# Expert attention: queries and keys four steps ahead, the bank copy between the exponents, the gating pieces spread over more steps, and the addition of the cosine and sine products on GpSimd

**Profile.** One profiled execution on the slowest core, in us unless ns is written; L12 is line 12 of the kernel. 1 busy time (PEld: TensorE's weight loads), 2 busy tenths in 40 slices (PEclk: granted clock), 3 DMA queues, 4 the chain that ended last, 5 costly groups with the idle time before them and its releaser, 6 DMA issues. The chain is left out here.

```text
span 3050.8 us, 61207 instructions
## 1 busy us (share of the span) xinstructions
PE 2807.0 (92%) x23617; PEld 1994.0 (65%) x23617; DVE 2524.1 (83%) x4174; ACT 1557.1 (51%) x3741; POOL 1389.8 (46%) x1537
## 2 busy tenths in 40 slices
PE   7999999997798888989998889899899999999998
PEld 5777777775455555555555555555688888888887
DVE  7888888885888888888888888888788788888886
ACT  6778777775344444444444444444434334343443
POOL 2444344342566666666666666666212222222222
PEclk9999999998899999999999999999999999999999
DMA  3111111110111111111111111113888878788782
GB/s 112 47 42 46 47 54 35 54 40 27 46 42 46 32 42 37 46 42 46 43 46 32 42 37 46 43 44 92 211 190 201 200 174 205 174 204 193 185 200 65
DMA packets 111265, 267.56 MB, mean 88 GB/s; under 512 B 18176, under 2 KB 63872, under 8 KB 94592
## 3 DMA queue, kind: packets, MB, share of 16 engines
q1 hardware_dynamic: 110976, 263.66, 33.9%
HBM read 211.16 MB, written 35.65 MB: 81 GB/s over the span
## 5 line engine op out<-in xcount | busy, mean ns | idle before, releaser
L111 PE MATMUL b_shared<-expert_weights,b_srcT 128*128 128x512 f16 (+1 forms) x3264 | 747.6, 378 | 71.7 <-DVE b_mixed L1097 68.2
L111 PE MATMUL c_acc<-output_weights,c_scaled 128*128 128x256 f16 x4096 | 677.8, 273 | 0.0
L111 PEld LDWEIGHTS b_shared<-expert_weights,b_srcT 128*128 128x128 f16 x3264 | 307.3, 98 | 427.7 <-DVE b_mixed L1097 91.3
L111 PE MATMUL c_acc<-expert_weights,c_scaled 128*128 128x256 f16 x2048 | 559.0, 273 | 6.2 <-DVE c_scaled L1631 6.2
L1245 ACT ACTIVATE b_probs<-b_pair,b_neg_max 128x256 f32<-128x256 f32 x512 | 238.7, 474 | 565.2 <-DVE b_neg_max L1104 565.2
L1743 ACT CAST c_scaled<-c_gated 128x1024 f16<-128x1024 f32 x256 | 259.1, 1012 | 498.2 <-DVE c_gated L1624 285.4
L935 POOL TENSOR_TENSOR b_partial<-b_mixed 128x512 f32<-128x512 f32 x256 | 349.2, 1364 | 302.4 <-DVE b_mixed L1097 291.4
L317 POOL TENSOR_SCALAR a_probs<-a_probs,a_inv_sum 128x256 f32<-128x256 f32 x512 | 256.4, 519 | 438.5 <-DVE a_inv_sum L380 438.5
L111 PEld LDWEIGHTS c_acc<-output_weights,c_scaled 128*128 128x128 f16 x4096 | 401.2, 98 | 48.6 <-issue 0.3
L1631 DVE TENSOR_TENSOR c_scaled<-c_gated,c_scaled 128x1024 f16<-128x1024 f32 x256 | 312.0, 1219 | 98.2 <-ACT c_scaled L1743 93.8
L1097 DVE TENSOR_TENSOR b_mixed<-b_shared,b_gate 128x512 f32<-128x512 f32 x512 | 348.0, 680 | 0.8 <-PE b_shared L111 0.8
(11 more groups left out here) (139 smaller groups left out, 5101.6 us busy)
## 6 DMA issues: line engine op xcount, KB each, us to landing
expert_weights<-gateT_scratch SPq DMA_DIRECT2D x256, 512.0 KB, 11.6
b_crossed<-b_plain SPq DMA_DIRECT2D x512, 32.0 KB, 2.0
headsT_scratch<-b_headsT SPq DMA_DIRECT2D x64, 256.0 KB, 2.8
expert_weights<-headsT_scratch SPq DMA_DIRECT2D x32, 512.0 KB, 11.3
a_raw_next<-in_b_weights SPq DMA_DIRECT2D x16, 656.0 KB, 4.0
b_raw_next<-in_c_wo SPq DMA_DIRECT2D x16, 512.0 KB, 4.0
a_x_in<-in_x SPq DMA_DIRECT2D x16, 256.0 KB, 3.0
a_ctx_raw<-in_ctxT SPq DMA_DIRECT2D x16, 256.0 KB, 4.2
```

The lines of the kernel that those rows point to most:

```text
L111: mm = nc.tensor.matmul(out, lhs(a), rhs(b), start=(first and n == 0), stop=(last and n == len(PASSES) - 1))
```

**Starting point.**

- time, median of 3 runs: 3053.68 us (3046.96 to 3054.3)
- profiled execution: 3052.62 us, its span 3050.8 us
- busy, whole span: PE 2807.0 (92%), DVE 2524.1 (83%), ACT 1557.1 (51%), POOL 1389.8 (46%)
- granted TensorE clock: 0.985 of full speed

**Reference program.**

```python
def _rope(x):                       # first 32 of 64 columns turned by position
    ...
    xr = concatenate([x1 * cos - x2 * sin, x1 * sin + x2 * cos], -1)
    return concatenate([xr, xp], -1)

def _gate(x, Wsel):
    s = sigmoid(einsum('bsd,hed->bhse', x, Wsel))
    _, idx = top_k(s, K)            # K = 2 of E = 8
    return s * one_hot(idx, E).sum(-2)

q = _rope(einsum('bsd,hdp->bhsp', x, Wq))
k = _rope(einsum('bsd,hdp->bhsp', x, Wk))
gv = _gate(x, Wsel_v)
v = einsum('bsd,bhse,hedp->bhsp', x, gv, Wv)
att = softmax(einsum('bhsp,bhtp->bhst', q, k) / sqrt(P))
o = einsum('bhst,bhtp->bhsp', att, v)
go = _gate(x, Wsel_o)
return einsum('bhsp,bhse,hepd->bsd', o, go, Wo)
```

**Patch.** Queries and keys are projected, copied and crossed four steps ahead and not three, and turned and split three ahead and not two. ScalarE copies their bank between the two pairs of exponents and not after them. GpSimd, and no longer VectorE, adds the sine product to the cosine product, right after it makes the former. The 17 gating pieces of the next sample are cut over steps 1 to 6 of a sample (before: 2 to 6). The loading, normalising and transposing of a coming sample's source moves to other steps, most of it earlier, and so do the rounding of the output weights and the gate logits. Left out of the diff below are the lines ahead of the loops, which start the first steps in the new order.

```diff
@@ -777,18 +777,18 @@
             i, s = g // PAIRS, g % PAIRS
             names = []
             if s == 0 and i + 1 < B:
-                names.append(("xT", i + 1, 0, 0))
-            if s == 1 and i + 1 < B:
                 names.append(("sel", i + 1, 0, 0))
             if s == 7:
                 names += [("gT", i, st, 0) for st in range(ST)]
+                if i + 2 < B:
+                    names.append(("xT", i + 2, 0, 0))
             return names
 
-        order = [("xT", 0, 0, 0), ("qk", 0, 0, 0), ("sel", 0, 0, 0), ("qk", 1, 0, 0), ("qk", 2, 0, 0)]
-        order += [("v", 0, k, st) for k in range(2) for st in range(ST)]
+        order = [("xT", 0, 0, 0), ("qk", 0, 0, 0), ("sel", 0, 0, 0)] + [("qk", n, 0, 0) for n in range(1, 4)]
+        order += [("v", 0, k, st) for k in range(2) for st in range(ST)] + [("xT", 1, 0, 0)]
         for g in range(STEPS):
             values_of = [("v", g + 1, k, st) for k in range(2) for st in range(ST)] if g + 1 < STEPS else []
-            ahead = [("qk", g + 3, 0, 0)] if g + 3 < STEPS else []
+            ahead = [("qk", g + 4, 0, 0)] if g + 4 < STEPS else []
             order += values_of[0:2] + ahead + values_of[2:4] + extra_jobs(g)
         number = {name: n for n, name in enumerate(order)}
         jobs_done = [sem(f"jobs_done{n}") for n in range(4)]
@@ -882,20 +882,22 @@
                 cross(g)
             load_next(0)
             store_src(0)
+            cross(2)
             store_src(1)
-            cross(2)
+            cross(3)
 
             for i in range(B):
                 store_heads_at = {2: 0, 4: 2, 6: 4}
                 for s in range(PAIRS):
-                    if s == 0 and 0 < i < B - 1:
-                        store_src(i + 1)
-                    if s == 1 and i + 2 < B:
-                        sp.wait_ge(src_stored[i % 2], 16 * (i // 2) + 16)
+                    if (i == 0 and s == 7) or (s == 1 and 0 < i < B - 2):
+                        store_src(i + 2)
+                    ahead = [n for n in ((2,) if PAIRS * i + s == 1 else (i + 3,) if s == 3 else ()) if n < B]
+                    for n in ahead:
+                        sp.wait_ge(src_stored[n % 2], 16 * (n // 2))
                         settle(sp, t)
-                        wait_done(sp, "xT", i, 0, 0)
+                        wait_done(sp, "xT", n - 2, 0, 0)
                         settle(sp, t)
-                        load_x(i + 2)
+                        load_x(n)
                     if s in store_heads_at:
                         store_heads(PAIRS * i + store_heads_at[s])
                     if s == 2:
@@ -904,8 +906,8 @@
                         sp.dma_start(low_dram[i, :, :], next_low[:]).then_inc(low_stored, 16)
                         if i + 1 < B:
                             load_next(i + 1)
-                    if PAIRS * i + s + 3 < STEPS:
-                        cross(PAIRS * i + s + 3)
+                    if PAIRS * i + s + 4 < STEPS:
+                        cross(PAIRS * i + s + 4)
                     if i == B - 1:
                         prefetch(s)
...
@@ -956,27 +958,40 @@
                 nc.gpsimd.tensor_tensor(crossed[:, g % 2], crossed[:, g % 2], sin_sb[:], ALU.mult)\
                     .then_inc(crossed_scaled, 1)
 
+            def across(g):
+
+                pool.wait_ge(crossed_scaled, g + 1)
+                wait_read(pool, "qk", g, 0, 0)
+                nc.gpsimd.tensor_tensor(turned[:, g % 2], turned[:, g % 2], crossed[:, g % 2], ALU.add).then_inc(rotated, 1)
...
             for g in range(STEPS):
                 i, s = g // PAIRS, g % PAIRS
                 sum_experts(g)
-                if g + 2 < STEPS:
-                    scale_crossed(g + 2)
+                if g + 3 < STEPS:
+                    scale_crossed(g + 3)
+                    across(g + 3)
                 values_low(g)
                 if g + 1 < STEPS:
                     sum_halves(g + 1, 0)
-                if s == 2 and i + 2 < B:
+                if s == 0 and 0 < i < B - 2:
                     rstd_of(i + 2)
+                if g == 5:
+                    rstd_of(2)
                 if g + 1 < STEPS:
                     sum_halves(g + 1, 1)
 
@@ -1060,14 +1075,10 @@
             def along(g):
 
                 dve.wait_ge(copied, g + 1)
+                if g >= 2:
+                    dve.wait_ge(qk_split, g - 1)
                 b = number["qk", g, 0, 0] % 4
                 nc.vector.tensor_tensor(turned[:, g % 2], shared[b][:], cos_sb[:], ALU.mult).then_inc(jobs_free[b], 1)
-
-            def across(g):
-
-                dve.wait_ge(crossed_scaled, g + 1)
-                wait_read(dve, "qk", g, 0, 0)
-                nc.vector.tensor_tensor(turned[:, g % 2], turned[:, g % 2], crossed[:, g % 2], ALU.add).then_inc(rotated, 1)
...
-            GATES_AT = {2: range(0, 3), 3: range(3, 7), 4: range(7, 12), 5: range(12, 15), 6: range(15, GATE_STEPS)}
+            qk_low(2)
+
+            GATES_AT = {1: range(0, 4), 2: range(4, 6), 3: range(6, 8), 4: range(8, 11), 5: range(11, 14),
+                        6: range(14, GATE_STEPS)}
 
             def between(g, place):
 
@@ -1153,20 +1166,24 @@
                 more = i + 1 < B
                 if s == 7 and place == 0:
                     scale_gates(i)
-                if i == 0 and s < 3:
-                    make_gates(0, (1,), range(6 * s + 2 * place, min(6 * s + 2 * place + 2, GATE_STEPS)))
+                if s == 0 and place == 0 and more:
+                    x_low(i + 1)
+                if g == 0:
+                    make_gates(0, (1,), range(6 * place, min(6 * place + 6, GATE_STEPS)))
                 if place < 2:
                     return
-                if s == 0 and more:
-                    x_low(i + 1)
-                if s == 1:
+                if s == 0:
+                    if 0 < i < B - 2:
+                        normalise(i + 2)
                     next_low_part(i)
-                    if i + 2 < B:
-                        moments_of(i + 2)
                 if s in GATES_AT and more:
                     make_gates(i + 1, (0, 1), GATES_AT[s])
-                if s == 7 and i + 2 < B:
-                    normalise(i + 2)
+                if g == 4:
+                    moments_of(2)
+                if g == 6:
+                    normalise(2)
+                if s == 7 and i + 3 < B:
+                    moments_of(i + 3)
 
             for g in range(STEPS):
                 ahead = g + 1 < STEPS
@@ -1175,17 +1192,15 @@
                     row_max(g + 1)
                     mix(g + 1, 0, 0)
                 between(g, 0)
-                if g + 2 < STEPS:
-                    across(g + 2)
                 if ahead:
                     mix(g + 1, 0, 1)
-                if g + 3 < STEPS:
-                    along(g + 3)
+                if g + 4 < STEPS:
+                    along(g + 4)
                 if ahead:
                     mix(g + 1, 1, 0)
                 between(g, 1)
-                if g + 2 < STEPS:
-                    qk_low(g + 2)
+                if g + 3 < STEPS:
+                    qk_low(g + 3)
                 if ahead:
                     mix(g + 1, 1, 1)
                 between(g, 2)
...
+            def round_next(i):
+                act.wait_ge(next_loaded, 16 * i + 16)
+                nc.scalar.activation(next_high[:, i, :], raw_next[:], ACT.Copy, scale=WS).then_inc(next_rounded, 1)
...
             for g in range(STEPS):
                 i, s = g // PAIRS, g % PAIRS
@@ -1286,15 +1309,14 @@
                 if g + 1 < STEPS:
                     exponent(g + 1, 0)
                 values_high(g)
+                if g + 4 < STEPS:
+                    copy_qk(g + 4)
                 if g + 1 < STEPS:
                     exponent(g + 1, 1)
-                if g + 2 < STEPS:
-                    qk_high_part(g + 2)
                 if g + 3 < STEPS:
-                    copy_qk(g + 3)
-                if s == 0:
-                    act.wait_ge(next_loaded, 16 * i + 16)
-                    nc.scalar.activation(next_high[:, i, :], raw_next[:], ACT.Copy, scale=WS).then_inc(next_rounded, 1)
+                    qk_high_part(g + 3)
+                if s == 7 and i + 1 < B:
+                    round_next(i + 1)
                 for name in extra_jobs(g):
                     read_extra(*name)
                 read_heads(g)
...
             for g in range(STEPS):
                 turn_probs(g)
@@ -1415,8 +1439,8 @@
                     scores(g + 1)
                     values(g + 1, 0, 0)
                     values(g + 1, 0, 1)
-                if g + 3 < STEPS:
-                    project_qk(g + 3)
+                if g + 4 < STEPS:
+                    project_qk(g + 4)
                 if g + 1 < STEPS:
                     values(g + 1, 1, 0)
                     values(g + 1, 1, 1)
```

More of the change, by code:

```diff
@@ L964, in _ @@
             scale_crossed(0)
+            across(0)
             scale_crossed(1)
+            across(1)
+            rstd_of(1)
```

(25 more changed lines are left out.)

**After the run.** The edit saved 3.2% of the run time.

| | before | after |
|---|---|---|
| time, median of 4 runs | 3051.4 us | 2952.99 us (2950.59 to 2954.17) |
| ratio to before | | 0.9678, 95% interval 0.9661 to 0.9694 |
| span of the profiled execution | 3050.8 us | 2951.3 us |
| from the first weighing of values to the last (128 steps) | 792.70 to 2164.76, 1372.1 us | 804.13 to 2062.88, 1258.8 us |
| from the last weighing to the end | 886.0 us | 888.4 us |

The kernel is 98 us faster. In the traces the 128 steps, counted from the first weighing of values to the last, are 113.3 us shorter; 11.4 us of that are given back ahead of the first weighing and 2.4 us behind the last.

What follows compares the result with a forecast made beforehand. VectorE set the pace of the 128 expert attention steps; relieved, TensorE's floor was 75.8 us per eight steps. Taking 79.5 us, 7.3 us less, times 16 samples, saved 116 us: predicted 2,937 us, range 2,895 to 3,000.

Steps and rivals of the forecast that it cites:

- the forecast 116 us: Whole kernel: eight steps 7.3 us shorter, times 16 samples, giving about 2,937 us; faster was given 0.93.
- the addition's 0.69 us a step: Expert attention steps: moving the addition to GpSimd takes 0.69 us a step off VectorE.
- VectorE's need: Expert attention steps: VectorE's work falls from about 9.3 to 8.6 us a step, below TensorE's 9.16.
- most of VectorE's wait for the copy, 1.17 us a step: Before the cosine product: the earlier copy should remove most of VectorE's 1.17 us wait a step.
- The cut of the 17 gating pieces: Steps of a sample: spreading the gating pieces keeps most steps near VectorE's mean of 8.6 us.
- The 79.5 us forecast for eight steps: Eight expert attention steps: 79.5 us, 7.3 us less, with allowance for heavy steps and GpSimd's longer chain.
- TensorE's least time for a sample, 75.8 us: Eight steps on TensorE: 73.3 us of light steps plus about 2.5 us for gate logits and transposes.
- The feared slow side: Expert attention: GpSimd becomes slowest at 11 us a step, value halves come late, time near 3,080 us; slower 0.04.
- 8.2 was forecast: GpSimd in the steps: about 6.9 us a step plus an addition of some 1.3 us, 8.2 us.

**Why the time fell by 98 us and not by the forecast 116 us, and which of its reasons held.**

**The main cause is the place of ScalarE's copy of the queries and keys.** The forecast counted on it beside the addition taken off VectorE and the new cut of the gating pieces; taking the addition off gave nothing, and the new cut only made up for what the rest of the change costs. Moving only that copy, from behind both pairs of exponents to between them, took the kernel before to 2952.06 us, a ratio of 0.969 (0.967 to 0.971); the whole change measured 2952.99 us, 0.9678 (0.9661 to 0.9694). With only that move undone the changed kernel took 3064.71 us, longer than the 3048.83 us of the kernel before. The chain is seen in one step of the kernel before, VectorE and ScalarE by the timeline (start, length, engine; the idle time before in brackets):

```profile
1411.03 1.21 DVE L1104 TENSOR_REDUCE b_neg_max<-b_pair 128x4 f32<-128x1024 f32 x1
...
1412.28 0.47 ACT L1245 ACTIVATE b_probs<-b_pair,b_neg_max 128x256 f32<-128x256 f32 x1 [2.42 <-DVE b_neg_max L1104]
...
1413.21 0.69 DVE L1070 TENSOR_TENSOR b_turned<-b_turned,b_crossed 128x512 f32<-128x512 f32 x1 [0.37 <-POOL b_crossed L956]
...
1414.39 0.62 ACT L1217 CAST b_qkT<-b_turned 128x512 f16<-128x512 f32 x1
...
1414.90 0.60 ACT L1210 COPY b_plain<-b_shared 128x512 f32<-128x512 f32 x1
1415.54 0.69 DVE L1064 TENSOR_TENSOR b_turned<-b_shared,b_cos 128x512 f32<-128x512 f32 x1 [1.03 <-ACT b_plain L1210]
```

VectorE ends its row maximum at 1412.24. Only then can ScalarE take the exponents, then the high part of queries and keys (L1217), then the copy (L1210), which ends at 1415.50. VectorE's next cosine product (L1064) waits for it, and all that stands behind the product in VectorE's list waits too: two mixings, on whose banks TensorE depends, the split of queries and keys, and the gating pieces. Between maximum and product VectorE has two mixings and the addition to do, and it stands for the rest. With the copy between the exponents, and nothing else changed, the same chain reads:

```profile
1213.02 1.22 DVE L1104 TENSOR_REDUCE b_neg_max<-b_pair 128x4 f32<-128x1024 f32 x1
...
1214.27 0.47 ACT L1245 ACTIVATE b_probs<-b_pair,b_neg_max 128x256 f32<-128x256 f32 x1 [2.42 <-DVE b_neg_max L1104]
...
1214.75 0.68 DVE L1070 TENSOR_TENSOR b_turned<-b_turned,b_crossed 128x512 f32<-128x512 f32 x1
...
1215.60 0.59 ACT L1210 COPY b_plain<-b_shared 128x512 f32<-128x512 f32 x1
...
1216.09 0.48 ACT L1245 ACTIVATE b_probs<-b_pair,b_neg_max 128x256 f32<-128x256 f32 x1
1216.22 0.69 DVE L1064 TENSOR_TENSOR b_turned<-b_shared,b_cos 128x512 f32<-128x512 f32 x1 [0.19 <-ACT b_plain L1210]
```

From the start of the maximum to the start of the product it is now 3.20 us where it was 4.51. VectorE's wait for the copy falls from 9.4 us in a sample to 0.5 us, and in one sample of each of these two kernels eight steps go from 86.75 to 81.16 us; all 128 go from 1372.1 to 1272.0 us. The steps in which TensorE stood for VectorE gain: in that sample the one of 10.93 us becomes 9.16, the one of 12.46 becomes 9.38. The light ones already ran at TensorE's 9.16 us. An earlier copy also lets the four small DMAs cross the halves earlier, but that counts for less: VectorE's wait for GpSimd's sine product, ahead of the addition, falls from 1.5 to 0.2 us in the sample.

TensorE's clock does not explain the gain. It was granted 0.98 of full speed over that sample before and 0.96 with the copy alone, and samples of the kernel before that had 1.00 took 86.75 us as well.

**The forecast that the addition's 0.69 us a step would come off VectorE's time was wrong.** It was summed as load. But the addition stood ahead of the product in the stretch between maximum and copy, at whose end VectorE had to wait anyway. With the addition alone moved to GpSimd the kernel took 3070.1 us against 3048.83 us of before, 1.006 to 1.0098 times as long. One of its steps:

```profile
1260.43 1.21 DVE L1109 TENSOR_REDUCE b_neg_max<-b_pair 128x4 f32<-128x1024 f32 x1
...
1261.57 1.27 DVE L1102 TENSOR_TENSOR b_mixed<-b_shared,b_gate 128x512 f32<-128x512 f32 x2
...
1262.62 1.27 POOL L963 TENSOR_TENSOR b_turned<-b_turned,b_crossed 128x512 f32<-128x512 f32 x1
...
1264.45 0.58 ACT L1211 COPY b_plain<-b_shared 128x512 f32<-128x512 f32 x1
...
1265.06 0.69 DVE L1075 TENSOR_TENSOR b_turned<-b_shared,b_cos 128x512 f32<-128x512 f32 x1 [2.22 <-ACT b_plain L1211]
```

VectorE ends its two mixings at 1262.84 and stands 2.22 us. Put back on VectorE in the changed kernel, the addition cost nothing: 2949.97 us. Why the addition alone is even a little slower is known in part. In the sample that holds this step the last step took 11.17 us where it took 9.60 before. TensorE had just stood 1.91 us for a cosine product; behind that its granted clock was 0.65 over 3.75 us, between its two levels of 1.2 and 2.4 GHz, and matmuls that take 1.09, 0.83 and 2.76 us elsewhere took 1.65, 1.46 and 3.14 us, which is the whole difference. Not every sample shows this, and the rest stays open. The Trainium skill, Perfetto Trace Analysis, section "Optimizing Scalar/DVE Operations", warns that moving operations between VectorE and GpSimd might not help, since they share a read port of SBUF. The outcome agrees, but the port is not the main reason here: VectorE's busy time did fall, by 5.0 us a sample, and the wait for the copy took it back.

**VectorE's need was forecast at 8.6 us a step and measured 9.0 us** (71.82 us in eight steps). Moving eight additions should have taken off 5.5 us a sample; in the whole change VectorE's busy time fell by 2.5 us. Some of its work grew: in one sample the split of queries and keys from 682 to 966 ns, the normalising, which also moved to another step, from 880 to 1386 ns. One instance, GpSimd's sum and VectorE's split:

```profile
1424.61 1.27 POOL L937 TENSOR_TENSOR b_partial<-b_mixed 128x512 f32<-128x512 f32 x1
1424.76 1.67 DVE L130 SCALAR_TENSOR_TENSOR b_qkT<-b_turned,b_qkT 128x512 f16<-128x512 f32 x1
```

The split starts 0.15 us after a 1.27 us sum on GpSimd and takes 1.67 us instead of 0.68. The Trainium skill, SBUF — State Buffer, section "SBUF: two separate sides", says that GpSimd and a VectorE operation with two inputs in SBUF take a shared port pair as an exclusive lock, and that the later one blocks. The rows agree: a split that waits for the end of that sum and then takes its usual 0.68 us would last 1.80 us, an estimate from these rows, where 1.67 was measured.

It is not the amount of GpSimd's work that stretches the split. The split's line over 1150 to 1950 us (times, busy us, mean ns) reads as follows in the changed kernel, in the changed kernel with the copy after the exponents again, and in the kernel before with the addition alone moved:

```profile
L130 DVE SCALAR_TENSOR_TENSOR b_qkT<-b_turned,b_qkT 128x512 f16<-128x512 f32 x81 | 78.0, 963 | 12.5 <-ACT b_qkT L1232 4.0
```

```profile
L130 DVE SCALAR_TENSOR_TENSOR b_qkT<-b_turned,b_qkT 128x512 f16<-128x512 f32 x74 | 50.4, 681 | 0.0
```

```profile
L130 DVE SCALAR_TENSOR_TENSOR b_qkT<-b_turned,b_qkT 128x512 f16<-128x512 f32 x73 | 49.7, 681 | 0.0
```

GpSimd makes the addition in all three and is busy 66 to 67 us in a sample. So the difference lies in when the split starts beside GpSimd's work, as in the instance above.

**The forecast that most of VectorE's wait for the copy, 1.17 us a step, would go was right for the move, but nearly half of it stayed** (0.53 us a step) because of the other part: without the addition VectorE reaches the product earlier than the copy. With the addition back on VectorE hardly any wait for the copy is left, and the kernel took 2949.97 us.

**The cut of the 17 gating pieces over six steps and not five** was forecast to keep most steps near VectorE's mean. It does: seven of eight steps take 9.15 to 10.57 us, and with the old cut the changed kernel took 2990.99 us, 38 us more. Yet the change as a whole is no faster than the copy alone, because its other parts cost about as much. With the copy, the fourth step ahead and the source and gate logits moved, but the old cut and the addition on VectorE, the kernel took 2978.64 us, 27 us more than with the copy alone. In the traces the whole change beats the copy alone in the steps (1258.8 against 1272.0 us from the first weighing to the last) and loses that ahead of them (the first weighing comes at 804.13 and not at 791.53 us). So the pieces of this change other than the copy cancel within the measurement.

**The 79.5 us forecast for eight steps came out at 79.42, in part by luck.** The forecast took TensorE's least time for a sample, 75.8 us, and added 3.7 us by judgement for the heavy steps and for GpSimd, not from rows. VectorE's load in a sample fell by less than half of what was forecast (2.5 us for 5.5), and putting the addition back on VectorE cost nothing. What the sum had at nothing was the start of the stage. The list ahead of the first step now holds one more projection of queries and keys, and the normalising of the second sample stands among the first gates and not behind the mixings. The first weighing of values comes at 804.13 us, where it came at 792.70. TensorE at the start of the kernel after, then before:

```profile
771.97 1.46 PE L1385 MATMUL b_pair<-b_qkT 64*128 64x256 f16 x12 [6.46 <-DVE b_qkT L130]
779.98 2.74 PE L111 MATMUL b_shared<-expert_weights,b_srcT 128*128 128x512 f16 x6 [6.55 <-DVE b_turned L1081]
...
804.13 0.85 PE L1410 MATMUL b_pair<-b_probsT,b_v 128*64 128x256 f16 x12
```

```profile
768.91 0.83 PE L1363 MATMUL b_pair<-b_qkT 64*128 64x256 f16 x12 [3.58 <-DVE b_qkT L130]
...
775.69 2.74 PE L111 MATMUL b_shared<-expert_weights,b_srcT 128*128 128x512 f16 x6 [3.50 <-DVE b_turned L1064]
...
792.70 1.49 PE L1388 MATMUL b_pair<-b_probsT,b_v 128*64 128x256 f16 x12
```

TensorE stands 6.46 us for the first split and 6.55 us for a cosine product, where it stood 3.58 and 3.50; that is 5.9 of the 11.4 us. Every kernel with the fourth step ahead and the moved source starts late (the first weighing at 804 to 806 us), with or without the addition and the new cut; the kernels with the copy or the addition alone do not (791.53 and 790.75). Which of the moved pieces costs it was not separated. These 11.4 us, with 2.4 us at the end, are most of the difference between the forecast 116 us and the 98 us measured; in the steps the forecast was off by 2.7 us (113.3).

**The feared slow side** was that GpSimd becomes the slowest engine, at 11 us a step. It did not: in the changed kernel it is busy 67.34 of 79.42 us, 8.4 us a step where 8.2 was forecast, and TensorE waits 1.0 us in all for its value halves in that sample.

**What to carry to other kernels.**

Time taken off a busy engine shortens nothing if it lies between an instruction that starts another engine's chain and a point where the engine stands until that chain comes back: it turns into waiting there. Look for such a round trip (here maximum, exponents, copy, product), and first move the piece that the engine waits for ahead of work that nobody awaits yet; two moved lines gave 93 us here, and moving the load gave none. When a change has several parts, run each part alone, since a sum that fits may hide parts that cancel.

**What the runs showed of the hardware.**

A VectorE operation can cost more beside GpSimd without GpSimd doing more. The split of queries and keys, with two inputs in SBUF, took 681 ns on average in two kernels in which GpSimd also made the addition, and 963 ns in the changed kernel, where GpSimd did the same work and the split fell beside its sums: in a sample 7.7 us for eight splits and not 5.5.

TensorE's clock fell after some waits and not after others of the same length. Behind a wait of 2.98 us in two samples of the kernel before, six matmuls took 2.74 us at a granted clock of 0.50, which is 1.2 GHz, in the one and 1.47 us at 1.00, which is 2.4 GHz, in the other (the clock is the third figure from the end):

```profile
1111.82:1114.49 2.67, 2.67 (x6) 0.73 (x6) 1.17 (x3) 2.61 (x9) 1.76 (x2) 0.50 0.00 0
1372.09:1373.56 1.47, 1.47 (x6) 0.51 (x6) 1.15 (x2) 1.47 (x7) 0.67 (x1) 1.00 0.00 0
```

It cost nothing there: this step and the next together took 25.00 us in the first sample and 24.98 us in the second, in which TensorE stood another 1.22 us for VectorE's split.
